# Graph attention with a two-hop residual layer: in the last batch, three of the sixteen score units go through ScalarE and GpSimd, two v tiles move behind the scores, and eight adjacency units load into another ring

**Profiler page.** How to read it: one execution, slowest core, us unless ns; L and a number is a source line. 1 busy time by engine, 2 the same in 40 slices (tenths; PEclk the granted TensorE clock), 3 DMA queues, 4 the chain that set the end, 5 groups by cost and what they waited for, 6 DMA issues and landing times.

```text
span 679.6 us, 14839 instructions
## 1 busy us (share of the span) xinstructions
PE 660.8 (97%) x4846; PEld 626.9 (92%) x4846; DVE 441.2 (65%) x1346; ACT 342.9 (50%) x816; POOL 390.3 (57%) x443
## 2 busy tenths in 40 slices
PE   8999999999999999999999999999999999999991
PEld 8899989999899998999889998999989999899980
DVE  3735766767647676477675676666765767646476
ACT  5924484246734376362842638525583346713343
POOL 4896677517873288533875257842678417844303
PEclk9999999999999999999999999999999999999996
DMA  8528117354272624527244271624617244222332
GB/s 315 165 72 302 50 43 223 98 167 167 78 233 77 218 75 123 185 77 231 62 155 154 97 242 47 193 99 160 210 35 262 81 162 141 89 98 86 101 109 78
DMA packets 59435, 94.48 MB, mean 139 GB/s; under 512 B 5392, under 2 KB 21904, under 8 KB 59408
## 3 DMA queue, kind: packets, MB, share of 16 engines
q1 hardware_dynamic: 58992, 93.87, 42.2%
q10 hardware_dynamic: 416, 0.27, 0.1%
HBM read 85.72 MB, written 8.39 MB: 138 GB/s over the span
## 4 chain that ended last, share of the span: by engine, by line
PE 95%; ACT 2%; DVE 2%; issue 1%; POOL 0%; DVEq 0%; POOLq 0%
PE hop L982 9%; PE hop L984 9%; PE hop L983 9%; PE hop L1063 9%; PE hop L1062 8%; PE hop L1064 8%; PE gen L982 7%; PE gen L984 7%; PE gen L983 7%; PE misc L982 2%; PE misc L984 2%; PE misc L983 2%; PE si_b L1176 2%; PE si_b L1177 2%; PE hop L1176 2%; PE hop L1177 2%
## 5 line engine op out<-in xcount | busy, mean ns | idle before, releaser
L391 POOL TENSOR_TENSOR a_lo<-m_unit,a_hi 128x512 fp32r<-128x512 f32 x128 | 163.8, 1295 | 32.0 <-ACT a_hi L539 20.8
L982 PE MATMUL hop<-z_cat,a_hi 128*128 128x256 f32 x512 | 144.8, 283 | 0.0
L984 PE MATMUL hop<-z_cat,a_lo 128*128 128x256 f32 x512 | 144.1, 281 | 0.0
L983 PE MATMUL hop<-z_cat,a_hi 128*128 128x256 f32 x512 | 144.0, 281 | 0.0
L1063 PE MATMUL hop<-y_cat,a_hi 128*128 128x258 f32 x480 | 136.0, 283 | 0.0
L1062 PE MATMUL hop<-y_cat,a_hi 128*128 128x258 f32 x480 | 135.8, 283 | 0.0
L1064 PE MATMUL hop<-y_cat,a_lo 128*128 128x258 f32 x480 | 134.3, 280 | 0.0
L479 POOL TENSOR_TENSOR xn<-xw,xn 128x256 f32<-128x256 f32 x64 | 47.2, 738 | 95.0 <-ACT xw L643 95.0
L982 PEld LDWEIGHTS hop<-z_cat,a_hi 128*128 128x128 f32 x512 | 96.4, 188 | 0.0
L983 PEld LDWEIGHTS hop<-z_cat,a_hi 128*128 128x128 f32 x512 | 96.4, 188 | 0.0
L984 PEld LDWEIGHTS hop<-z_cat,a_lo 128*128 128x128 f32 x512 | 96.4, 188 | 0.0
(11 more groups left out here) (190 smaller groups left out, 1482.1 us busy)
## 6 DMA issues: line engine op xcount, KB each, us to landing
m_unit<-adjT_dram SPq DMA_DIRECT2D x128, 256.0 KB, 5.2
stage<-adj_dram SPq DMA_DIRECT2D x128, 256.0 KB, 4.5
stage<-xT_dram SPq DMA_DIRECT2D x32, 256.0 KB, 3.8
xn<-x_dram SPq DMA_DIRECT2D x16, 512.0 KB, 4.8
out_dram<-v_sb SPq DMA_DIRECT2D x14, 512.0 KB, 3.4
out_dram<-v_sb SPq DMA_DIRECT2D x3, 256.0 KB, 2.1
xw<-Wk_dram SPq DMA_DIRECT2D x1, 512.0 KB, 5.8
xn<-bk_dram SPq DMA_DIRECT2D x1, 384.0 KB, 8.0
```

The source lines that it names most:

```text
L391: TT(a_lo[:, jt, cols], m_unit[:, u % MR, :], a_hi[:, jt, cols].bitcast(F32), ALU.subtract)\
L982: mm(o, l_hi, r_hi, start=first, stop=False)
L983: mm(o, l_hi, r_lo, start=False, stop=False)
L984: return mm(o, l_lo, r_hi, start=False, stop=last)
```

**Timings so far.**

| what | value |
|---|---|
| time, median of 3 runs | 684.11 us (683.9 to 684.26) |
| time of the profiled execution | 681.44 us |
| its span in the trace | 679.6 us |
| busy share of the span: PE, DVE, ACT, POOL | 97%, 65%, 50%, 57% |
| last score unit issued by PE / last unit begun by DVE | 663.79 us / 665.15 us |
| w_part reduced (L970) | 665.88 us |
| PE from 664.2 us to the end | two small operations, at 666.30 and 667.62 us |

**Computes.**

```
# layer 0: e = leaky_relu(s_i + s_j), T = row-normalised adj * exp(e)
H  = x@Wk0 + (T@x)@Wk1 + (T@T@x)@Wk2 + biases
x1 = layernorm(x + relu(H))
# layer 1, where the change acts
q, k   = split(x1 @ W_qk.T)            # 64 columns each
v      = x1 @ W_v.T
scores = q @ k.T / 8                   # 1024 x 1024
w      = softmax(sum(scores * adj, axis=-1), axis=nodes)
out    = layernorm(x1 + w * v)
```

**Modification.** In the slot of the last back (not front), units 4, 7 and 10 are no longer read by DVE. ACT copies each from PSUM to a free part of xw, POOL multiplies the copy with the adj unit in SBUF, and ACT sums the product into w_part. DVE takes the other 13 units. The v tiles 6 and 7 are computed behind score unit 15 instead of between units 5 and 8, and the copies of v tiles 5, 6 and 7 to SBUF are left out in this slot: the output step reads these tiles from PSUM, as before. Adj units 8 to 15 are loaded into m_unit, whose contents are used up by then, without a wait on the scores.

```diff
@@ -140,6 +140,8 @@
             return bank(U_V + j) if front else gen[(2, 0, 1)[j % 3]]
 
 
+        DRAIN_ACT = (4, 7, 10)
+        DRAIN_DVE = tuple(u for u in range(SU) if u not in DRAIN_ACT)
         LO_AT_HOP2 = ((), (), (), (), (0, 1), (2,), (3,), (4,))
         M_AT_HOP2 = ((0, 1), (2, 3), (4, 5), (6, 7), (8, 9), (10, 11), (12,), (13,))
         XW_AT_FIRST = (0, 1, 2, 4, 6, 8, 9, 10)
@@ -160,6 +162,9 @@
         last_dve = sem("last_dve")
         pv_last = sem("pv_last")
         y2_pool = sem("y2_pool")
+        drain_copied = sem("drain_copied")
+        drain_times = sem("drain_times")
+        drain_summed = sem("drain_summed")
 
         s_const = sem("s_const")
         s_id0 = sem("s_id0")
@@ -240,6 +245,17 @@
 
             return batch * per_batch + c
 
+        def drain_adj(u):
+
+            return stage[:, u, :] if u < SR else m_unit[:, u - SR, :]
+
+        def wait_drain_adj(eng, g, u):
+
+            if u < SR:
+                eng.wait_ge(s_adjs[u], nth(g, 16 * (SU // SR), 16))
+            else:
+                eng.wait_ge(s_adja[u - SR], nth(g + 1, 16, 16))
+
         def has_prior(batch):
 
             return not isinstance(batch, int) or batch > 0
@@ -304,6 +320,13 @@
                 sp.dma_start(stage[:, v % SR, :],
                              adj[g].rearrange("(n p) j -> p n j", p=P)[:, it, h * HALF:(h + 1) * HALF])\
                     .then_inc(s_adjs[v % SR], 16)
+
+            def load_adj_last(g, v):
+
+                sp.wait_ge(a_lo_done, nth(g, UNITS, UNITS))
+                sp.dma_start(m_unit[:, v - SR, :],
+                             adj[g].rearrange("(n p) j -> p n j", p=P)[:, v - NT, HALF:2 * HALF])\
+                    .then_inc(s_adja[v - SR], 16)
 
             def load_weights(group, sem_):
                 for dst, src in group:
@@ -365,7 +388,10 @@
                         load_adj_a(f, u)
                 if back:
                     for v in range(SR, SU):
-                        load_adj_s(g, front, v)
+                        if front:
+                            load_adj_s(g, front, v)
+                        else:
+                            load_adj_last(g, v)
 
             run_slots(sp, slot)
             for h in range(NH):
@@ -492,6 +518,11 @@
                     bias_sum()
                     for nt in range(NT):
                         add_bias(f, nt)
+                if back and not front:
+                    for k, u in enumerate(DRAIN_ACT):
+                        pool.wait_ge(drain_copied, k + 1)
+                        wait_drain_adj(pool, g, u)
+                        TT(xw[:, k, :], xw[:, k, :], drain_adj(u), ALU.mult).then_inc(drain_times, 1)
                 if front and back:
 
                     pool.wait_ge(x1_dve, nth(g, TPH, TPH))
@@ -594,6 +625,17 @@
                 if j % TPH == 0 and tail:
                     act.wait_ge(s_out[j // TPH], nth(g - 1, 16, 16))
                 nc.scalar.copy(v_sb[:, j, :], v_bank(front, j)[:, 0:D]).then_inc(v_copied, 1)
+
+            def drain_copy(g, k):
+                u = DRAIN_ACT[k]
+                act.wait_ge(s_done, nth(g, SU, u + 1))
+                nc.scalar.copy(xw[:, k, :], score[u % 4][:, :]).then_inc(drain_copied, 1)
+
+            def drain_sum(k):
+                h, it = divmod(DRAIN_ACT[k], NT)
+                act.wait_ge(drain_times, k + 1)
+                nc.scalar.activation(xw[:, k, :], xw[:, k, :], ACT.Identity, accum_out=w_part[:, it, h:h + 1])\
+                    .then_inc(drain_summed, 1)
 
             def slot(s, front, back, tail):
                 f, g, t = s, s - 1, s - 2
@@ -682,8 +724,16 @@
                     x1t_hi_copy(g, front, 3)
                     qk_hi_copy(g, front, 1)
                     v_copy(g, front, tail, 3)
-                for j in range(0 if front else TPH, NT):
-                    if front and j < 4:
+                    v_copy(g, front, tail, 4)
+                    drain_copy(g, 0)
+                    drain_copy(g, 1)
+                    drain_sum(0)
+                    drain_copy(g, 2)
+                    drain_sum(1)
+                    drain_sum(2)
+                    return
+                for j in range(NT):
+                    if j < 4:
                         a_hi_unit(f, g, back, 12 + j)
                     v_copy(g, front, tail, j)
 
@@ -776,6 +826,15 @@
                                        ALU.mult, ALU.mult, accum_out=w_part[:, it, h:h + 1])\
                     .then_inc(w_part_done, 1)
 
+            def drain_unit(g, u):
+
+                h, it = divmod(u, NT)
+                dve.wait_ge(s_done, nth(g, SU, u + 1))
+                wait_drain_adj(dve, g, u)
+                V.scalar_tensor_tensor(drain_adj(u), score[u % 4][:, :], 1.0, drain_adj(u),
+                                       ALU.mult, ALU.mult, accum_out=w_part[:, it, h:h + 1])\
+                    .then_inc(w_part_done, 1)
+
             def moments(b, h, aggr, var):
 
                 half = slice(TPH * h, TPH * h + TPH)
@@ -799,6 +858,8 @@
 
             def last_rows(t):
 
+                dve.wait_ge(v_copied, nth(t, NT, TPH + 1))
+                dve.wait_ge(v_done, nth(t, NT, NT))
                 for n in range(TPH, NT):
                     v = v_sb[:, n, :] if n == TPH else v_bank(False, n)[:, 0:D]
                     V.scalar_tensor_tensor(xn[:, n, :], v, p_col[:, n:n + 1], xn[:, n, :], ALU.mult, ALU.add)\
@@ -958,15 +1019,16 @@
                     normalise_x1(g, front, 6)
                     normalise_x1(g, front, 7)
                     x1t_lo_part(g, front, 2)
-                    score_unit(g, 0)
+                    drain_unit(g, 0)
                     x1t_lo_part(g, front, 3)
                     for u in range(1, TPH):
-                        score_unit(g, u)
+                        drain_unit(g, u)
                     qk_lo_part(g, front, 1)
-                    for u in range(TPH, SU):
-                        score_unit(g, u)
-
-                dve.wait_ge(w_part_done, nth(g, SU, SU))
+                    for u in DRAIN_DVE[TPH:]:
+                        drain_unit(g, u)
+                    dve.wait_ge(drain_summed, len(DRAIN_ACT))
+
+                dve.wait_ge(w_part_done, nth(g, SU, SU if front else len(DRAIN_DVE)))
                 V.tensor_reduce(w_col[:, :], w_part[:, :, :], AX_X, ALU.add).then_inc(w_col_done, 1)
                 dve.wait_ge(w_col_done, nth(g, 1, 1))
                 V.tensor_reduce(w_max[:, :], w_col[:, :], AX_X, ALU.max).then_inc(wmax_done, 1)
@@ -1164,6 +1226,10 @@
                         pe.wait_ge(x1t_lo_done, nth(g, 4, u + 1))
                     else:
                         pe.wait_ge(h_done, nth(g, NT, NT - 3 + u))
+                elif u >= 4 and not front and u - 4 in DRAIN_ACT:
+                    pe.wait_ge(drain_copied, DRAIN_ACT.index(u - 4) + 1)
+                elif u >= 4 and not front:
+                    pe.wait_ge(w_part_done, nth(g, SU, DRAIN_DVE.index(u - 4) + 1))
                 elif u >= 4:
                     pe.wait_ge(w_part_done, nth(g, SU, u - 3))
                 if u == TPH:
@@ -1193,7 +1259,8 @@
 
                     if tail and it == 1:
                         pe.wait_ge(wmax_done, nth(t, 1, 1))
-                        pe.wait_ge(v_copied, nth(t, NT, NT))
+                        if back:
+                            pe.wait_ge(v_copied, nth(t, NT, NT))
                         nc.tensor.transpose(p_max, w_max[:, :].to_broadcast([P, P]), ident[:, :])\
                             .then_inc(max_done, 1)
                     if tail and it == 2:
@@ -1258,14 +1325,10 @@
                     v_tile(g, front, 3)
                     v_tile(g, front, 4)
                     v_tile(g, front, 5)
-                    score_unit(g, front, 4)
-                    score_unit(g, front, 5)
+                    for u in range(TPH, SU):
+                        score_unit(g, front, u)
                     v_tile(g, front, 6)
-                    score_unit(g, front, 6)
-                    score_unit(g, front, 7)
                     v_tile(g, front, 7)
-                    for u in range(NT, SU):
-                        score_unit(g, front, u)
 
             run_slots(pe, slot)
```

**Effect.** Change in run time: -0.33%.

The changed kernel takes 679.71 us (median), the kernel before 681.87 us in the same comparison: a ratio of 0.9967, 95% interval 0.9956 to 0.9978, so faster by 0.22% to 0.44%. That is 2.2 us, with an interval of 1.5 to 3.0 us. Within the lower level the medians are 681.54 us before (12 executions) and 679.54 us after (14), within the upper 684.11 us (5) and 682.12 us (3): 2.0 us less in each.

The account below looks back on a forecast made before the run. PE was taken to bound the whole span, but DVE's score units the last drain. A gain of 2.2 us, less 0.3 us and 0.3 us, left 1.6 us off 684.11 us: 682.5 us, range 681.6 to 683.6 us.

Parts of the forecast that it names:

- The bound and DVE's row: Last batch's drain: DVE's score units set the end; nine steps of 0.61 us instead of twelve, reduction 2.2 us sooner.
- PE's delay of units 8 and 11: Last batch's drain: PE waits for banks, so these two units come some 0.3 us late in all.
- POOL slowing DVE: Last batch's drain: six DVE units beside a busy POOL take 0.05 us more each, costing 0.3 us.
- The early adj loads: Last batch's drain: they take the ring's wait away from units 8 to 15; no size given.
- The slack of the detour: Drain, POOL and ACT: the last sum ends near 663.1 us, ahead of the reduction at 663.66 us.
- the feared case: Drain: POOL and DVE slow each other, the last sum ends the stage about 2.5 us later; 685.0 us, no separate chance.
- The level: Whole kernel's time: the range was hung on 684.11 us, three runs at the upper level; 682.5 us predicted.

**Why the direction was right and the time was missed.**

**Main cause.** In the last batch nothing hides DVE's row of score units, and what that row saved here came off the end one for one. The change takes the stretch from DVE's second k_cat subtraction to the reduction of w_part from 9.68 to 7.85 us, 1.83 us of a span difference of 2.1 us; the chain behind the reduction is 13.72 us in both. Two effects make the gain: with the v tiles behind the scores PE feeds DVE without gaps (0.83 us: with this and the early loads alone, all units on DVE, the stretch took 8.85 us), and with three units on the detour (ACT copies the unit, POOL multiplies, ACT sums) DVE's row is shorter (another 1.00 us).

**The detour needs the other two parts.** With the v tiles left between the scores it brought only 0.39 us (9.29 us), as DVE then stood waiting for PE, 0.48 and 0.94 us before two units. With adj units 8 to 15 left in the ring of eight places the gain became a loss (10.46 us): the load of unit 12 had to wait for POOL's first multiplication, and the loads behind it in SyncE's order waited with it. The early loads into m_unit alone, in the kernel before, brought nothing (9.68 us).

**The bound and DVE's row: right.** The prediction had DVE's units as what sets the end, with a start 1.85 us after the subtraction, nine steps of 0.61 us and a chain behind them that stays. Measured: 1.86 us, nine steps of 0.61 us, a chain of 13.72 us in both. Between the last step and the reduction it reckoned 0.12 us; the changed kernel has 0.19 us there. That the chain stayed is not a matter of course: with the v tiles back between the scores it took 14.00 us, mostly as two small matmuls in it ran at a granted clock of 0.50 (0.59 us instead of 0.38 us).

**PE's delay of units 8 and 11: right in size, wrong in reason.** It was put at 0.3 us for banks not yet read; the trace has 0.29 us, but PE ran from score unit 4 to 15 at 0.457 us a unit without a stop. DVE waits where it skips a unit, since PE then has two units to make, 0.91 us, within one DVE step.

**POOL slowing DVE: the mis-sized term.** It was put at 0.3 us, since DVE's instruction of the front (128x512, with a per-row factor) averages 740 ns and the score instruction 690 ns, and the first often runs beside POOL. The measured cost is nil: with POOL busy from 657.98 to 662.04 us the score instructions take 0.69 us at a step of 0.61 us, as they do without POOL, and POOL's multiplications take 1.30 us, as in the rest of the kernel. The 50 ns belong to the other instruction, whose shortest of 128 executions took 727 ns. The kernel before could have told: there a score unit at 589.50 us took 0.69 us inside a POOL instruction that ran from 589.39 to 590.69 us, and all 128 score units took 0.68 to 0.70 us. The Trainium skill, page "SBUF — State Buffer", section "Who interferes with whom", says of such a pair: "A DVE instruction with at most one SBUF input, outside the 2-port perf modes, does not contend with GpSimd". The score instruction reads one operand from PSUM and one from SBUF, and the trace agrees: 0.69 us beside POOL and without it. Without this term the sum would have been 1.9 us, against 1.83 us measured; most of that difference is the 0.07 us ahead of the reduction.

**The early adj loads: right in direction, too cautious in weight.** The prediction mentioned them in one sentence as taking away a wait. No unit of the last twelve had waited for a load before the change; but with the detour and the moved v tiles and without the early loads the stretch took 0.78 us longer than in the kernel before.

**The slack of the detour: right.** The last sum ends 0.87 us before DVE's last unit, so the feared case, in which POOL's chain ends the stage at 685.0 us, did not come up. How many units the detour could take beyond three was not tried.

**The level: the step that put the time outside the range.** The prediction subtracted 1.6 us from 684.11 us and gave 681.6 us as its lower bound; the measured time is 679.71 us. Beside it the kernel before took 681.87 us, not 684.11 us; hung on that, the same 1.6 us would have given 680.3 us and the same range 679.4 to 681.4 us, which holds the measured time. The missing 2.2 us are no effect of the change: the times of either kernel fall into two levels some 2.5 us apart, and the three executions of the changed kernel at the upper level (of 17, median 682.12 us) lie inside the stated range. In the traces the levels part at the start of the program. The first group of projections gives its first result to DVE at 12.32 us in an execution of 681.44 us (kernel before) and at 14.85 us in one of 683.24 us (v tiles behind the scores and early loads, all 16 units on DVE), and that distance stays up to the drain (656.20 and 658.72 us). No execution of the two compared kernels at the upper level was traced, so that theirs has the same origin is not shown. The page before had shown a profiled execution of 681.44 us beside three times near 684 us; 1.6 us off that execution is 679.8 us, so the range should have reached below that.

**What to carry to other kernels.**

In a drain, where one engine's row ends the program, shortening the row pays one for one only as far as its feed keeps up: lay the feeder's pace per unit (here 0.457 us, with 0.71 us for each tile in between) and the landing of each load beside the new row. The tiles had cost the old row 0.83 us and would have cost the new one 1.44 us; the loads had cost the old row nothing and would have cost the new one 2.61 us. Move work that nobody waits for behind the feed, and look for buffers whose last user has gone when a ring begins to bind. Judge a change of 2 us in 680 by the stretch that it acts on, from one unchanged event to the next, and take the spread between the profiled execution and the timed ones as part of the range.

**What was not expected of the hardware.**

In the traces the two levels come from PE's first work. In the execution of 683.24 us (all 16 units on DVE) a row of eight small matmuls from 5.97 us on took 1.71 us, against 0.95 us in the 681.44 us execution of the kernel before, and the first projections (timeline of PE) follow each other at 0.22 us until 14.35 us and at 0.12 us from 14.7 us on:

```profile
13.69 0.42 PE L1039 MATMUL gen<-w_hi,xt_lo 128*128 128x262 f32 x1
13.91 0.42 PE L1037 MATMUL gen<-w_hi,xt_hi 128*128 128x262 f32 x1
...
14.83 0.28 PE L1039 MATMUL gen<-w_hi,xt_lo 128*128 128x262 f32 x1
14.94 0.28 PE L1037 MATMUL gen<-w_hi,xt_hi 128*128 128x262 f32 x1
```

In the 681.44 us execution of the kernel before, the same matmuls run at 0.12 us from 11.44 us on:

```profile
11.44 0.28 PE L983 MATMUL gen<-w_lo,xt_hi 128*128 128x262 f32 x1
11.57 0.28 PE L984 MATMUL gen<-w_hi,xt_lo 128*128 128x262 f32 x1
```

DVE's first use of their results, in the 681.44 us and then in the 683.24 us execution:

```profile
12.32 0.17 DVE L727 TENSOR_TENSOR logit<-gen,c_add 128x6 f32<-128x6 f32 x1 [2.57 <-PE gen L984]
```

```profile
14.85 0.17 DVE L771 TENSOR_TENSOR logit<-gen,c_add 128x6 f32<-128x6 f32 x1 [3.23 <-PE gen L1039]
```

The granted clock in the records is 1.00 of full speed in all these stretches, so they do not say why; this stays open.

A smaller effect of the same engine: in the kernel with the detour and the old ring of eight PE stood idle for 3.06 us ahead of the transpose of the maximum, which then took 0.47 us at a granted clock of 0.66 over the microsecond around it and 0.50 (1.2 of 2.4 GHz) behind it. In the changed kernel, with an idle time of 0.45 us, it took 0.32 us at 1.00 (2.4 GHz).
